# First graph layer: softmax operations on groups of 16 steps, weighted one-hots made in one operation, a wider mask product and a ring of 14 ticks

## The diff under test

The small operations of the softmax (`gat_max`, `gat_logit`, `gat_weight`, `gat_pair`) run once for a group of GT = 4 ticks (16 steps) instead of once a tick; taking the maximum of the masked logits stays once a tick (`gat_top`). The weighted one-hots are made on VectorE in one operation from the node numbers and the weights (`gat_hot`), where before VectorE made plain ones and ScalarE scaled them. The mask takes the transposed one-hots in one product of 512 columns. The ring has 14 ticks in place of 10, the lags are longer, and `magn` is overwritten in place of `plus`.

```diff
-RT = 10
+RT = 14
+GT = 4
+GW = GT * GRP
...
-                e.tensor_tensor(hot_bf[t % HR][:, :, :], iota_free[:, :].unsqueeze(1).to_broadcast([P, GRP, P]),
-                                local[0][:, i:i + GRP].unsqueeze(2).to_broadcast([P, GRP, P]),
-                                ALU.is_equal).then_inc(hot_made, 1)
...
+            def gat_hot(t):
+                g, q = t // GT, t % GT * GRP
+                e.wait_ge(weight_made, g + 1)
+                if t > 1:
+                    e.wait_ge(product_done, t - 1)
+                for s in range(GRP):
+                    i = t * GRP + s
+                    ins = e.tensor_scalar(hot[t % 2][:, s, :], iota_free[:, :], local[0][:, i:i + 1],
+                                          small["weight"][:, g % 2, q + s:q + s + 1], ALU.is_equal, ALU.mult)
+                    if s < GRP - 1:
+                        yield
+                ins.then_inc(hot_weighted, 1)
+                yield
...
-            for t in range(TICKS + 9):
-                pieces = []
-                for lag, fn in ((3, gat_max), (8, gat_sum), (5, gat_logit), (3, f_plus_of), (1, gat_hot), (3, gat_turn)):
+            for t in range(TICKS + 12):
+                pieces = [gat_top(t - 3)] if 0 <= t - 3 < TICKS else []
+                for lag, fn in ((6, gat_max), (8, gat_logit)):
+                    if (t - lag) % GT == 0 and 0 <= t - lag < TICKS:
+                        pieces.append(fn((t - lag) // GT))
+                for lag, fn in ((11, gat_sum), (3, f_plus_of), (10, gat_hot), (1, gat_turn)):
...
-                e.wait_ge(weight_made, t + 1)
-                if t > 1:
-                    e.wait_ge(product_done, t - 1)
-                for s in range(GRP):
-                    ins = e.activation(hot[t % 2][:, s, :], hot_bf[t % HR][:, s, :], ACT.Copy, scale=weight[:, s:s + 1])
-                ins.then_inc(hot_weighted, 1)
...
-                for lag, fn in ((3, f_soft), (1, gat_dst), (6, gat_weight), (5, f_made_of)):
...
+                for lag, fn in ((4, gat_dst), (9, gat_weight)):
+                    if (t - lag) % GT == 0 and 0 <= t - lag < TICKS:
+                        fn((t - lag) // GT)
+                for lag, fn in ((3, f_soft), (5, f_made_of)):
+                    if 0 <= t - lag < FTICKS:
                         fn(t - lag)
...
                 e.matmul(bk[:, :], neg_big_row[:, :], ones_row[0:1, :], start=True, stop=False)
+                e.matmul(bk[:, :], big_ident[:, :], hot_t[t % HT][:, :], start=False, stop=False)
+                e.wait_ge(ring[t % RT], ring_value("gat", t))
                 for s in range(GRP):
-                    o = bk[:, s * P:(s + 1) * P]
-                    e.matmul(o, hot_bf[t % HR][:, s, :], big_ident[:, :], start=False, stop=False)
...
-                for lag, fn in ((7, gat_product), (4, gat_pair), (2, gat_mask), (4, f_filter), (2, f_hidden_of)):
+                if (t - 7) % GT == 0 and 0 <= t - 7 < TICKS:
+                    gat_pair((t - 7) // GT)
+                for lag, fn in ((10, gat_product), (2, gat_mask), (4, f_filter), (2, f_hidden_of)):
```

More of the change, by code:

```diff
@@ L37 @@
 EPS = 1e-5
-RT = 10
+RT = 14
+GT = 4
+GW = GT * GRP
 RING = RT * GRP
-SPAN = 16 * GRP
-ARENA_WORDS = 29900
+SPAN = 4 * GW
+ARENA_WORDS = 30056
 BAD_SRC = 8000
@@ L48 @@
 EC = FTICKS * GRP * P
-HR = 6
+HT = 9
 SETS = [list(range(b, min(b + GRP, NB))) for b in range(0, NB, GRP)]
@@ L191, in build_program @@
         self_tmp = sb("self_tmp", [P, NB + 1])
-        small = {n: sb("s_" + n, [P, 4, GRP]) for n in
+        small = {n: part([P, 2, GW]) for n in
                  ("top", "logit", "new", "old", "drop", "edge", "edge2", "weight", "scale")}
-        joined = [sb(f"joined{k}", [P, GRP, 2]) for k in range(2)]
+        joined = [part([P, GW, 2]) for k in range(2)]
         stats = sb("stats", [P, NB, 6])
@@ L247, in build_program @@
         part_t = part([NB + 1, 2, P])
-        hot_bf = [part([P, GRP, P], BF16) for _ in range(HR)]
-        hot_t = [part([P, GRP * P], BF16) for _ in range(3)]
+        hot_t = [part([P, GRP * P], BF16) for _ in range(HT)]
         local_row = [part([P, GRP * P], BF16) for _ in range(3)]
@@ L252, in build_program @@
         magn = [part([P, GRP * P]) for _ in range(2)]
-        plus = [part([P, GRP * P]) for _ in range(2)]
         filters = [part([P, GRP, D]) for _ in range(2)]
@@ L257, in build_program @@
         hot = [part([P, GRP, P]) for _ in range(2)]
+        gat_w, att_prod = gathered[:, 4, :], gathered[:, 5, 0:D]
         order_row, order_col, order_index, order_src = (
@@ L288, in build_program @@
         x_loaded, weights_loaded = sem("x_loaded"), sem("weights_loaded")
[L289 to L292, removed]
+        order_made, scalar_moved, order_soft, row_ready, row_turned, col_made, src_in = (
+            sem("order_" + n) for n in ("made", "scalar_moved", "soft", "row_ready", "row_turned", "col_made", "src_in"))
+        start_in, local_made, local_out = (sem(n) for n in ("start_in", "local_made", "local_out"))
         descents_made, descents_summed, keys_made = sem("descents_made"), sem("descents_summed"), sem("keys_made")
@@ L324, in build_program @@
         m_out = [sem(f"message_out{k}") for k in range(MT)]
-        (hot_made, hot_turned, masked, max_taken, dst_put, parts_split, drop_made, paired, pair_taken,
+        (hot_turned, masked, max_taken, dst_put, parts_split, drop_made, paired, pair_taken,
          edge_made, weight_made, scale_made, hot_weighted, product_done, summed) = (
-            sem("gat_" + n) for n in ("hot_made", "hot_turned", "masked", "max_taken", "dst_put", "parts_split",
+            sem("gat_" + n) for n in ("hot_turned", "masked", "max_taken", "dst_put", "parts_split",
                                       "drop_made", "paired", "pair_taken", "edge_made", "weight_made",
@@ L365, in sum_place @@
         def sum_place(t, s):
-            return bank[4 + t % 2 + 2 * (s // 3)][:, (s % 3) * (D + 2):(s % 3) * (D + 2) + D + 1]
-        def pair_place(t):
-            return bank[6 + (t + 1) % 2][:, 2 * P:2 * P + 6 * GRP]
+            if s == 0:
+                return bank[6][:, t % 2 * 2 * P:t % 2 * 2 * P + D + 1]
+            return bank[4 + t % 2][:, (s - 1) * (D + 2):(s - 1) * (D + 2) + D + 1]
+        pair_place = bank[7][:, 0:6 * GW]
         def steps_before(at):
@@ L604, in vector @@
                     e.sem_clear(f_log)
-                    e.scalar_tensor_tensor(plus[0][:, 0:P], bank[0][:, P:2 * P], neg_col["L1_gnn_be1"][:, 0:1],
+                    e.scalar_tensor_tensor(magn[0][:, 0:P], bank[0][:, P:2 * P], neg_col["L1_gnn_be1"][:, 0:1],
                                            magn[0][:, 0:P], ALU.max, ALU.add).then_inc(f_plus, 1)
@@ L668, in gat_turn @@
             def gat_turn(t):
                 e.wait_ge(local_row_in[t % 3], 16 * (t // 3 + 1))
-                if t >= 3:
-                    e.wait_ge(paired, t - 2)
-                e.tensor_scalar(hot_t[t % 3][:, :], local_row[t % 3][:, :], iota_part[:, 0:1], None, ALU.is_equal
+                if t >= HT:
+                    e.wait_ge(paired, (t - HT) // GT + 1)
+                e.tensor_scalar(hot_t[t % HT][:, :], local_row[t % 3][:, :], iota_part[:, 0:1], None, ALU.is_equal
                                 ).then_inc(hot_turned, 1)
@@ L674, in gat_turn, with gat_top @@
                 yield
[L676 to L682, removed]
+            def gat_top(t):
+                q = t % GT * GRP
@@ L683, in gat_max @@
                 e.wait_ge(masked, t + 1)
-                e.tensor_reduce(top, bank[2][:, :].rearrange("p (s n) -> p s n", s=GRP), AX.X, ALU.max
+                e.tensor_reduce(small["top"][:, t // GT % 2, q:q + GRP],
+                                bank[2][:, :].rearrange("p (s n) -> p s n", s=GRP), AX.X, ALU.max
                                 ).then_inc(max_taken, 1)
                 yield
-                e.wait_ge(max_taken, t + 1)
-                q = own(e.tensor_tensor(logit, top, a_dst[:, i:i + GRP], ALU.add))
+            def gat_max(g):
+                i, r, c = g * GW, g % 2, g * GW % SPAN
+                top, logit, new, old, drop = (small[n][:, r, :] for n in ("top", "logit", "new", "old", "drop"))
+                before, now = parts[:, 0, 1, c:c + GW], parts[:, 0, 1, c + 1:c + 1 + GW]
+                if g and c == 0:
+                    e.wait_ge(drop_made, g)
+                    own(e.tensor_copy(parts[:, 0, 1, 0:1], parts[:, 0, 1, SPAN:SPAN + 1]))
+                e.wait_ge(max_taken, (g + 1) * GT)
+                q = own(e.tensor_tensor(logit, top, a_dst[:, i:i + GW], ALU.add))
@@ L693, in gat_max @@
                 after(q)
-                q = own(e.tensor_tensor(new, new, self_max[:, i:i + GRP], ALU.max))
+                q = own(e.tensor_tensor(new, new, self_max[:, i:i + GW], ALU.max))
                 yield
                 after(q)
-                if t >= SPAN // GRP:
-                    e.wait_ge(paired, t - SPAN // GRP + 1)
```

(152 more changed lines are left out.)

21 lines of the change are left out of this document (6 added, 15 removed).

## The computation

```python
# first layer: N = 6250 nodes, E = 100000 edges and one loop per node, D = 128
h = x @ W; a_s = h @ att_src; a_d = h @ att_dst
e = leaky_relu(a_s[src] + a_d[dst], 0.2)
seg_max = segment_max(e, dst)
e = exp(e - seg_max[dst])
denom = segment_sum(e, dst)
out = segment_sum(h[src] * (e / (denom[dst] + 1e-16))[:, None], dst) + bias
# second layer's filter, computed by the same loop, needs no node data
f = (softplus(edge @ We1 + be1) - LOG2) @ We2 + be2
```

## Where the time went without the edit

| what | value |
|---|---|
| median of three runs | 6157.0 us |
| the profiled execution, its time | 6159.68 us |
| the profiled execution, its span | 6157.6 us |
| running sums of the first layer (L753), first and last start | 228.4 and 1774.3 us |
| ticks in the stretch 1000 to 1500 us | 64 (256 weighted one-hots, four a tick) |
| weighted one-hots on ScalarE (L1110), one 128x128 | 391 ns |
| plain one-hots on VectorE (L663), 128x512 to bf16 | 683 ns |
| transposed one-hots on VectorE (L672), 128x512 bf16 | 350 ns |
| VectorE's operations on four columns (L688 to L739), each | 152 to 219 ns |
| mask product (L1349), 128x128 bf16, four a tick | 229 ns |
| first row of the mask (L1346), 1x512 bf16 | 388 ns |
| GpSimd's wait for product L1375 in the same stretch | 171.5 us |

### Its profile

The page is one execution under the profiler, slowest core; times in us unless marked ns, Lnnn a source line. Parts: engine busy times, 40 slices in busy tenths (PEclk is TensorE's granted clock), DMA queues, the critical chain, the costliest instruction groups (busy, mean ns, idle before and its releaser), DMA issues. The chain is left out here.

```text
span 6157.6 us, 61568 instructions
## 1 busy us (share of the span) xinstructions
PE 2912.8 (47%) x15033; PEld 2355.0 (38%) x15033; DVE 2784.6 (45%) x9204; ACT 1397.2 (23%) x4575; POOL 3431.8 (56%) x3625
## 2 busy tenths in 40 slices
PE   1678777776766653333333362333333223333335
PEld 1455555555555553322332242232222222222323
DVE  3688778786674442332332252233223523323324
ACT  4576555554546652000000020000000000000001
POOL 0555555554522225666666636666666366666663
PEclk8788899888977776555555575555555555555556
DMA  3544444444438884111111111111111311111113
GB/s 69 148 125 127 121 119 123 116 122 117 120 68 254 252 247 128 46 46 46 47 46 47 46 43 46 46 46 46 46 47 46 46 46 47 46 47 46 46 46 47
DMA packets 460089, 517.48 MB, mean 84 GB/s; under 512 B 85627, under 2 KB 358863, under 8 KB 459734
## 3 DMA queue, kind: packets, MB, share of 16 engines
q0 software_dynamic: 131072, 301.89, 19.3%
q1 hardware_dynamic: 325780, 210.91, 12.2%
q10 hardware_dynamic: 2882, 0.70, 0.1%
HBM read 386.68 MB, written 126.50 MB: 83 GB/s over the span
## 5 line engine op out<-in xcount | busy, mean ns | idle before, releaser
L1470 PE MATMUL bank<-arena 128*128 128x128 f32 x4992 | 1201.3, 416 | 2458.7 <-DVE arena L871 1717.5
L1545 POOL DMA_INDIRECT arena<-node_table,pick x1664 | 1605.3, 965 | 925.5 <-issue 482.1
L1470 PEld LDWEIGHTS bank<-arena 128*128 128x128 f32 x4992 | 1031.3, 306 | 2628.4 <-DVE arena L871 1832.6
L859 DVE TENSOR_TENSOR acc<-acc,bank 128x128 f32 x2496 | 717.9, 288 | 2526.5 <-remote 1840.6
L1545 POOL DMA_INDIRECT arena<-gat_table,pick x832 | 857.7, 1031 | 736.4 <-PE bank L1375 517.7
L1545 POOL DMA_INDIRECT arena<-message_table,pick x832 | 803.0, 965 | 383.0 <-issue 240.8
L1159 ACT COPY xt<-bank 128x512 f32<-128x512 f32 (+1 forms) x39 | 21.6, 553 | 2405.6 <-PE bank L1422 2405.6
L871 DVE TENSOR_TENSOR arena<-iota_free,local 128x512 f32<-128x512 f32 x624 | 429.5, 689 | 4.2 <-issue 2.8
L1459 PE MATMUL bank<-arena 128*128 x1664 | 320.4, 370 | 216.1 <-DVE arena L894 211.2
L1459 PEld LDWEIGHTS bank<-arena 128*128 128x128 f32 x1664 | 297.8, 274 | 238.7 <-issue 237.4
L1624 POOL DMA_DIRECT2D message_table<-arena x208 | 114.2, 549 | 401.8 <-DVE arena L894 397.9
(11 more groups left out here) (225 smaller groups left out, 4002.5 us busy)
## 6 DMA issues: line engine op xcount, KB each, us to landing
arena<-filter_table SPq DMA_DIRECT2D x832, 64.0 KB
message_table<-arena POOLq DMA_DIRECT2D x208, 256.0 KB, 3.9
filter_table<-arena SPq DMA_DIRECT2D x196, 256.0 KB
xt<-edge_cols SPq DMA_DIRECT2D x131, 256.0 KB
arena<-local_rows SPq DMA_DIRECT2D x208, 128.0 KB
arena<-local_rows POOLq DMA_DIRECT2D x52, 512.0 KB, 6.8
arena<-node_table,pick POOLq DMA_INDIRECT x1664
arena<-edge_cols SPq DMA_DIRECT2D x65, 256.0 KB
```

What stands on the lines that cost most here:

```text
L859: e.tensor_tensor(a, a, bank[6 + t % 2][:, s * P:(s + 1) * P], ALU.add).then_inc(sums, 1)
L1470: ins = e.matmul(bank[6 + n % 2][:, s * P:(s + 1) * P], hot[n % 2][:, s, :], gathered[:, slot(n, s), 0:D], start=True, stop=True)
L1545: e.indirect_dma_start(out=dst, out_offset=None, in_=table, in_offset=bass.IndirectOffsetOnAxis(ap=index, axis=0)).then_inc(done, 16)
```

## A guess before measuring

A serial tick through ScalarE, VectorE and TensorE: 2.05 + 4.3 + 6.5 + 0.2 = 13.1 us, 11.8 after the sort; 155 and 41 ticks plus 180 us make about 2700 against 1550, so 7300 us, range 6950 to 7700.

## On the chip

Run time went up by 20.4%.

The changed kernel takes 7415.15 us (median of nine runs) against 6159.61 us for the kernel before (median of ten); the ratio is 1.2035, with a 95% interval of 1.2023 to 1.2048. One of the nine runs took 9646.43 us; the ratio leaves it out. The change made the kernel 20% slower.

A forecast was written before the change was run, and what follows sets the result against it.

The forecast's parts named there:

- The loop that was forecast: Between about 228 and 1780 us: hidden product, softplus, plus, VectorE's one-hots and other work, then TensorE's whole tick, serially, 13.1 us.
- 1.5 us a tick: Work the change was to take from VectorE, of 6.2 us a tick; thirteen small operations run once in four ticks.
- 2.05 us of softplus: ScalarE's softplus in each tick, from the start of its first pass to VectorE's release: 2.05 us.
- 4.3 us on VectorE with the plus: VectorE's part of a tick: plus 0.75, four one-hots, one transposed one-hot, background piece, three sums, small pieces; 4.3 us.
- 6.5 us on TensorE: TensorE's whole tick: 5.5 us at the old clock of 0.90, taken as 6.5 us at 0.76.
- 0.2 us of handovers: Allowance of 0.2 us in each tick's sum for handovers.
- a one-hot for 0.16 us: Each of the four weighted one-hots in VectorE's part of a tick was taken as 0.16 us.
- 11.8 us once the background sort is over: A tick after the background sort ends was to take 11.8 us in place of 13.1; 41 such ticks were counted.
- The 180 us that I added for the two ends of the stage: 180 us for the ends, added to 155 ticks of 13.1 us and 41 of 11.8 us for about 2700 us.
- the 196 softpluses that I counted: The stage was counted as 155 ticks of 13.1 us and 41 of 11.8 us.
- about 0.76: TensorE's clock in the stage, expected lower with long gaps, near the 0.76 of a stretch 62% busy.
- the case that this wait does not close the loop: VectorE runs far enough ahead; the tick falls to TensorE's 5.9 us or so, kernel near 5780 us; faster by over 0.2%: 0.1.

## Looking back

### Why the prediction held, and which of its terms were off

The forecast was 7300 us with a range of 6950 to 7700 us, slower; 7415 us was measured. The loop that was forecast is the one that the runs show. The total came out closer than its terms.

**The main cause.** In the changed kernel TensorE's product waits for weighted one-hots that VectorE makes in the same loop count, behind its wait for the second layer's softplus; that softplus starts only at the end of TensorE's count before. So each tick runs ScalarE, VectorE and TensorE one after the other, and TensorE's wait for those one-hots is 1177 of the 1253 us in which it does nothing in the stage. With the product and the sums one count later and nothing else changed, the kernel took 6060 us in place of 7415 us. With the four one-hots put ahead of that wait, lags as they were, it took 6267 us. With the product brought into the count of its one-hots in the old kernel, it took 7321 us in place of 6165 us.

**The step from work to path.** I counted that the change takes work from every engine and still forecast a loss, because the work taken away wasn't on the path that closed. The measured waits say the same: TensorE waited for the one-hots in 207 of 208 ticks, while VectorE's busy time in 500 us of the stage fell from 395 to 189 us. The work saved on VectorE was itself mis-sized: I forecast 1.5 us a tick, on the ground that the two ways of making one-hots cost about the same. VectorE's busy time a tick fell from 6.2 to 5.4 us, as four new one-hots of 0.339 us stand in place of one operation of 0.683 us.

**The terms of the tick.** A tick was added up as 2.05 us of softplus, 4.3 us on VectorE with the plus (the operations as listed add up to 4.4), 6.5 us on TensorE and 0.2 us of handovers, in all 13.1 us. The turn from one softplus to the next measures it. While the background sort runs, the average turn is 13.9 us. Those of them that hold a product have 6.1 us from the softplus to the product, a little under the forecast, and 7.9 us from the product to the next softplus. TensorE's part is the one that was too small, by 1.4 us. Within VectorE's 4.3 us two errors cancel. I took a one-hot for 0.16 us, from an operation of the same shape with one per-partition scalar. It is 0.339 us long with two, and starts stand 0.26 us apart where another operation follows. But all of VectorE's operations overlap a little: the background's two of 0.68 us start 0.60 us apart, and a sum of 0.34 us is followed after 0.26 us.

**The ticks without the sort.** I forecast 11.8 us once the background sort is over; the last 27 turns take 13.5 us on average. The way from softplus to product falls to 5.4 us, by 0.7 us in place of 1.3. In one such turn, from 2609.72 to 2622.17 us, three small operations of a group stand ahead of the last one-hot where the sort's would be. TensorE's part does not fall: it is 8.0 us on average.

**The closeness of the total.** The 191 turns between the first and the last softplus of the stage took 2642 us. At the sizes that I forecast for a turn they would take 2467 us, 175 us less, and yet the kernel missed the forecast by 115 us only. The 180 us that I added for the two ends of the stage stood on no row. After the last softplus, 138 us pass to the start of the last sum, and four of the 196 softpluses that I counted come before the stage. So part of the closeness is luck.

**The clock.** I expected about 0.76, from a stretch in which TensorE was 62% busy; it was 0.69 over the stage, where it was 56% busy. That explains about half of what TensorE's part lacked: 5.5 us at 0.90 make 7.2 us at 0.69. For the rest, the windows of the kernel after show where the high level falls, in the turn whose softplus starts at 1513.33 us:

```profile
core 0: us, PE busy (x) PEld busy (x) DVE busy (x) ACT busy (x) POOL busy (x), PEclk, DMA share, GB/s
1513.30:1519.70 6.40, 0.00 (x0) 0.00 (x0) 4.32 (x15) 2.91 (x7) 0.23 (x1) 0.82 0.46 113
1519.70:1522.00 2.30, 2.29 (x9) 1.89 (x9) 1.16 (x2) 0.04 (x1) 0.00 (x0) 0.50 0.00 0
1522.00:1526.70 4.70, 4.70 (x21) 3.19 (x20) 0.95 (x2) 0.00 (x0) 3.71 (x4) 0.77 0.19 42
```

While TensorE does nothing the granted clock is 0.82, and at the first product it is 0.50. An average over the stage counts that idle time in, so it is higher than the clock at which the work runs. The eight products, first after the idle time, take 2.09 us, and the eight filter products that start 5.00 us later take 1.16 us. In other turns the clock stays low for the whole burst: with the first product at 2600.57 us the filter products take 2.08 us, and TensorE's part is 9.15 us. Of the 179 ticks in which the eight filter products stand in the trace as one group, they took under 1.3 us in 93 and over 1.8 us in 63. The Trainium skill, "TensorE: Matmul & The Clock Gate", section "What's actually happening", says that the throttled state of 1.2 GHz is the default and that activity releases it to 2.4 GHz. The turn at 1519.71 us agrees in that the burst begins slow after 6.42 us of idle time and ends fast; the turn at 2600.57 us does not, as its 9.15 us of nearly unbroken work stay slow.

**What the change would have brought without the coupling.** With the product and the sums one count later, the tick is 6.7 us in place of 7.4 us and the kernel takes 6060 us, 1.6% less than before. That is a smaller gain than the 5780 us that I named for the case that this wait does not close the loop. Such a kernel still has TensorE 80% busy in the stage (1137.04 of 1422 us), and most of the rest is waits for VectorE and ScalarE. Which of the change's parts brings the 1.6% was not tried.

### What to carry to other kernels

In a software pipeline of engines that each work through their own list, write down for every wait how many loop counts lie between maker and user, and what stands ahead of the maker in its engine's list. If a user early in its list waits for a maker of its own count, and the maker stands behind a wait for the user's engine's last work of the count before, the whole count is serial, whatever work was saved. A change that moves an operation to another engine moves it behind that engine's waits too: give the user one more count, or put the maker ahead of the wait, and look for a wait with one entry per tick in the trace.

### What the runs showed of the hardware

Neither the longer gap nor the smaller busy share went with the lower clock. In the old kernel with only the product and its sums moved one count earlier, TensorE is 71% busy from 1000 to 1500 us at a clock of 0.56. In one turn it waits 4.33 us before the product and then works for 9.60 of 9.60 us, all at 0.50; of 182 groups of eight filter products 181 took over 1.8 us. The changed kernel is 56% busy in the same stretch at 0.68; its wait is longer, 6.42 us in one turn, and yet the filter products take 1.16 us there. Why is open: the bursts differ in their instructions (four narrow mask products of bf16 against one wide one), and no run separates this. So a loss worked out with a clock taken from another stretch's busy share, or from gaps alone, can be off: the old kernel with this move took 7321 us, 420 us above the top of the range expected for it.

A `tensor_scalar` of 128x128 f32 with a per-partition scalar in each of its two operations took 0.339 us (mean of 140 in 500 us), while the one of the same shape with a single such scalar, at the kernel's start, took 0.16 us. Whether the second scalar causes this was not isolated.
